# A four-layer graph attention network: masks of the second and fourth layer read from memory, fourth-layer projection a tile later

### What does this kernel compute?

```python
# layer 1 (layer 2 is of the same form, with a leaky ReLU)
h = relu(fa[:, :, None, :] + fb[:, None, :, :])
att = einsum('bijo,o->bij', h, W2) + where(adj > 0, 0.0, NEG_INF)
x = layernorm(x + einsum('bij,bjc->bic', softmax(att, -1), x))
...
# layer 4: eight heads
scores = einsum('bmhd,bnhd->bhmn', q, k) * scale + edge_bias[edges]
scores = where(edges > 0, leaky_relu(scores, 0.2), -1e9)
out = einsum('bhmn,bnhd->bmhd', softmax(scores, -1), v).reshape(b, m, h * d)
x = layernorm(x + out @ Wp + bp)
```

### What does the change do?

1. Layer 1 stores each mask, now bf16, in memory; for the tiles of layer 2 the SyncE queue loads the mask, and GpSimd makes none. An int32 tile of 512 KB is no longer loaded there, and a 256 KB one takes its place.
2. Layer 4 also loads its masks from memory, the first two at the end of layer 3; its GpSimd makes none.
3. In layer 4 the projection moves from the second gap of a tile's slot 2 to the first gap of slot 1, one tile later (three tiles behind instead of two). The query product moves from the second gap of slot 0 to that of slot 2. The 16 steps of the weighted sum are in six gaps (3, 3, 3, 2, 3, 2) and no longer in five (4, 3, 3, 3, 3). `OT` gets a second buffer, and the variance step on VectorE moves from slot 0 to slot 3.

```diff
@@ additive_layers
             for k in range(K):
-                if k >= 2:
+                if 2 <= k < M + 2:
                     sp.wait_ge(mask_ready, k - 1)
-                m = k % (nb * tiles)
-                sp.dma_start(adj_in[:, k % 2, :], adj[m * P:(m + 1) * P, :]).then_inc(adj_loaded[k % 2], 16)
+                    sp.dma_start(mask_rows[tile_rows(k - 2), :], mask[:, k % 2, :]).then_inc(mask_stored[k % 2], 16)
+                if k < M:
+                    sp.dma_start(adj_in[:, k % 2, :], adj[tile_rows(k), :]).then_inc(adj_loaded[k % 2], 16)
+                else:
+                    sp.wait_ge(min_ready, k - 1)
+                    sp.wait_ge(mask_stored[k % 2], 16 * (M // 2))
+                    sp.dma_start(mask[:, k % 2, :], mask_rows[tile_rows(k - M), :]).then_inc(mask_loaded[k % 2], 16)
...
                     gp.wait_ge(min_ready, k - 1)
+                    gp.wait_ge(mask_stored[k % 2], 16 * (k // 2))
...
-                    if i == 4:
+                    if i == 4 and k < M:
                         make_mask(k)
...
-                dve.wait_ge(mask_ready, k + 1)
+                if k < M:
+                    dve.wait_ge(mask_ready, k + 1)
+                else:
+                    dve.wait_ge(mask_loaded[k % 2], 16 * ((k - M) // 2 + 1))
@@ heads_layer
-        STEPS = {0: (0, 4), 1: (4, 7), 3: (7, 10), 4: (10, 13), 5: (13, 16)}
+        STEPS = {0: (0, 3), 1: (3, 6), 3: (6, 9), 4: (9, 11), 5: (11, 14), 6: (14, 16)}
...
-            if (r, gap) == (0, 1) and m + 1 < T:
+            if (r, gap) == (2, 1) and m + 1 < T:
                 return [("query", *divmod(m + 1, tiles))]
-            if (r, gap) == (2, 1) and 2 <= m < T + 2:
-                return [("project", *divmod(m - 2, tiles))]
+            if (r, gap) == (1, 0) and 3 <= m < T + 3:
+                return [("project", *divmod(m - 3, tiles))]
...
             def load(m):
-                sp.wait_ge(mask_ready, m)
-                sp.dma_start(adj_in, adj[m * P:(m + 1) * P, :]).then_inc(adj_loaded, 16)
+                sp.wait_ge(min_ready, HEADS * (m - 1))
+                sp.dma_start(mask[:, m % 2, :], mask_rows[m * P:(m + 1) * P, :]).then_inc(mask_loaded[m % 2], 16)
...
-            make_mask(0)
-            for m in range(T + 2):
-                if m + 1 < T:
-                    make_mask(m + 1)
-                if m >= 2:
-                    add_heads(m - 2)
-                    normalise(m - 2)
+            for m in range(T):
+                add_heads(m)
+                normalise(m)
...
-                if m >= 1:
-                    act.wait_ge(aux_made, done("project", *divmod(m - 1, tiles)))
+                if m >= 2:
+                    act.wait_ge(aux_made, done("project", *divmod(m - 2, tiles)))
...
-                if r == 0 and 3 <= m < T + 3:
+                if r == 3 and 3 <= m < T + 3:
                     deviations(m - 3)
@@ build
-                       mask=sg("a_mask", [P, 2, n]), ...
+                       mask=sg("a_mask", [P, 2, n], BF16), ...
-        adj_in3 = sb("adj_in3", [P, n], I32)
+        mask3 = sb("mask3", [P, 2, n], BF16)
-                       OT=sg("OT", [P, HEADS, P])[:, :, :], ...
+                       OT=sg("OT", [P, 2, HEADS, P]), ...
@@ column_layer
-            sp.dma_start(adj_in3, adj[0:P, :]).then_inc(adj_loaded3, 16)
+            for m in range(2):
+                sp.dma_start(mask3[:, m, :], mask_rows[m * P:(m + 1) * P, :]).then_inc(mask_loaded3[m], 16)
```

More of the change, by code:

```diff
@@ L47, with additive_layers @@
 ACT_AT = {(q, p, kind): i for i, (s, q, p, kind) in enumerate(ACT_UNITS)}
-def additive_layers(nc, adj, X, rest, later, w, buf, small, ident, nb, n):
+def additive_layers(nc, adj, mask_rows, X, rest, later, w, buf, small, ident, nb, n):
     tiles = n // P
@@ L56, in additive_layers @@
     K = G * tiles
+    M = nb * tiles
     BLO, BHI, BLOS, ALH, THI = buf["BLO"], buf["BHI"], buf["BLOS"], buf["ALH"], buf["THI"]
@@ L123, in additive_layers @@
         later_loaded = sem("later_loaded")
+        mask_stored, mask_loaded = ([sem(f"mask_{s}{i}") for i in range(2)] for s in ("stored", "loaded"))
         rest_loaded, mask_ready, min_ready, probs_ready = sem("rest_loaded"), sem("mask_ready"), sem("min_ready"), sem("probs_ready")
@@ L137, in _, with tile_rows @@
         def _(sp):
+            def tile_rows(m):
+                return slice(m * P, (m + 1) * P)
             for k in range(K):
-                if k >= 2:
+                if 2 <= k < M + 2:
                     sp.wait_ge(mask_ready, k - 1)
-                m = k % (nb * tiles)
-                sp.dma_start(adj_in[:, k % 2, :], adj[m * P:(m + 1) * P, :]).then_inc(adj_loaded[k % 2], 16)
+                    sp.dma_start(mask_rows[tile_rows(k - 2), :], mask[:, k % 2, :]).then_inc(mask_stored[k % 2], 16)
[5 more added lines that the diff above has]
+                    sp.dma_start(mask[:, k % 2, :], mask_rows[tile_rows(k - M), :]).then_inc(mask_loaded[k % 2], 16)
                 if k == 1:
@@ L581, with heads_layer @@
 HEAD_SLOPE = 0.2
-def heads_layer(nc, adj, out, w, X, buf, adj_loaded, small, ident, nb, n):
+def heads_layer(nc, mask_rows, out, w, X, buf, mask_loaded, small, ident, nb, n):
     tiles = n // P
@@ L591, in heads_layer @@
     Q, xT, bias, Xr, Zs = buf["Q"], buf["xT"], buf["bias"], buf["Xr"], buf["Z"]
-    adj_in, mask, ZT, OT, prod = buf["adj_in"], buf["mask"], buf["ZT"], buf["OT"], buf["prod"]
+    mask, ZT, OT, prod = buf["mask"], buf["ZT"], buf["OT"], buf["prod"]
     part, y, yn, den, low, rden = buf["part"], buf["y"], buf["yn"], buf["den"], buf["low"], buf["rden"]
@@ L601, in heads_layer @@
         psA = ctx.enter_context(nc.psum_tensor("m3A", [P, HALF], F32))
-        mask_ready, xr_loaded = sem("mask_ready"), sem("xr_loaded")
+        xr_loaded = sem("xr_loaded")
         scored, leaky_ready, min_ready, probs_ready, turned, weighed, o_out = (
@@ L658, in _ @@
             for m in range(T + 3):
-                if m + 1 < T:
+                if 1 <= m and m + 1 < T:
                     load(m + 1)
@@ L669, in _ @@
         def _(gp):
-            def make_mask(m):
-                gp.wait_ge(adj_loaded, 16 * (m + 1))
-                if m >= 2:
-                    gp.wait_ge(min_ready, HEADS * (m - 1))
-                gp.nop(nofuse=True)
-                gp.tensor_scalar(mask[:, m % 2, :], adj_in, NEG, -NEG, ALU.mult, ALU.add).then_inc(mask_ready, 1)
             def add_heads(m):
@@ L734, in aux @@
                     for h in range(HEADS):
-                        last = pe.matmul(psA[:, h * C:(h + 1) * C], OT[:, h, :], w["Wvp"][:, h, :],
+                        last = pe.matmul(psA[:, h * C:(h + 1) * C], OT[:, m % 2, h, :], w["Wvp"][:, h, :],
                                          start=True, stop=True)
@@ L806, in copy_o @@
                 act.wait_ge(weighed, m + 1)
-                if m >= 1:
-                    act.wait_ge(aux_made, done("project", *divmod(m - 1, tiles)))
-                act.activation(OT.rearrange("p h (a i) -> p a h i", i=32),
+                if m >= 2:
+                    act.wait_ge(aux_made, done("project", *divmod(m - 2, tiles)))
+                act.activation(OT[:, m % 2, :, :].rearrange("p h (a i) -> p a h i", i=32),
                                psO[:, :, 0:32 * HEADS].rearrange("p a (h i) -> p a h i", i=32), ACT.Copy).then_inc(o_out, 1)
@@ L828, in masked_min @@
                 if k % PAIRS == 0 and e == 0:
-                    dve.wait_ge(mask_ready, m + 1)
+                    dve.wait_ge(mask_loaded[m % 2], 16 * (m // 2 + 1))
                 if k >= 4:
@@ L941, in build @@
     adj = a["adj"]
+    mask_rows = nc.dram_tensor("mask_rows", (nb * n, n), BF16, kind="Internal").ap()
     with ExitStack() as ctx:
@@ L956, in build @@
                        hid_p=sg("a_hid_p", [P, RING_P, n]), hid_a=sg("a_hid_a", [P, RING_A, n]), adj_in=sg("a_adj_in", [P, 2, n], I32),
-                       mask=sg("a_mask", [P, 2, n]), Z=sg("a_Z", [P, n])[:, :], PT=sg("a_PT", [P, n]),
+                       mask=sg("a_mask", [P, 2, n], BF16), Z=sg("a_Z", [P, n])[:, :], PT=sg("a_PT", [P, n]),
                        OT=sg("a_OT", [P, tiles, P])[:, :, :], y=sg("a_y", [P, tiles * C])[:, :],
@@ L987, in build @@
             additive_constants(nc, w, raw)
-            additive_layers(nc, adj, X, x_rows(tiles, nb * tiles), later, w, buf, small, ident[:, :], nb, n)
+            additive_layers(nc, adj, mask_rows, X, x_rows(tiles, nb * tiles), later, w, buf, small, ident[:, :], nb, n)
         cur = 0
@@ L995, in build @@
                   scale=float(C) ** -0.5)
-        adj_in3 = sb("adj_in3", [P, n], I32)
-        adj_loaded3 = ctx.enter_context(nc.semaphore("m3adj_loaded"))
+        mask3 = sb("mask3", [P, 2, n], BF16)
+        mask_loaded3 = [ctx.enter_context(nc.semaphore(f"m3mask_loaded{i}")) for i in range(2)]
         with ExitStack() as l2:
@@ L1014, in build @@
```

(10 more changed lines are left out.)

### What does the profiler show before the change?

The page is one execution under the profiler, slowest core; times in us unless marked ns, Lnnn a source line. Parts: engine busy times, 40 slices in busy tenths (PEclk is TensorE's granted clock), DMA queues, the critical chain, the costliest instruction groups (busy, mean ns, idle before and its releaser), DMA issues. The chain is left out here.

```text
span 5225.9 us, 118915 instructions
## 1 busy us (share of the span) xinstructions
PE 4643.1 (89%) x48920; PEld 1850.1 (35%) x48920; DVE 4896.1 (94%) x5715; ACT 4792.8 (92%) x5793; POOL 3861.0 (74%) x3578
## 2 busy tenths in 40 slices
PE   7888888888888999989999999988799999999998
PEld 2222222222222223223232232334454554454554
DVE  7999999999999999999999999977699999999998
ACT  7999999999999999999999999969688888888887
POOL 8999999999999999999999999964122222222323
PEclk9999999999999999999999999989799999999999
DMA  1000000000000000000000000016211011101100
GB/s 44 21 21 21 21 17 21 21 21 21 17 22 21 21 21 21 21 17 21 21 21 21 17 21 21 21 32 189 72 35 32 28 36 32 35 28 36 32 28 16
DMA packets 144927, 155.32 MB, mean 30 GB/s; under 512 B 52294, under 2 KB 119622, under 8 KB 144390
## 3 DMA queue, kind: packets, MB, share of 16 engines
q1 hardware_dynamic: 143686, 147.65, 9.5%
q10 hardware_dynamic: 704, 0.07, 0.0%
HBM read 137.20 MB, written 2.10 MB: 27 GB/s over the span
## 5 line engine op out<-in xcount | busy, mean ns | idle before, releaser
L189 POOL TENSOR_SCALAR a_hid_p<-a_BLOS,a_PHI,a_PLO 128x1024 f32<-128x1024 f32 x2688 | 3153.6, 1197 | 82.8 <-PE apsS L315 70.2
L439 DVE SCALAR_TENSOR_TENSOR a_hid_p<-apsB,a_THI,a_hid_p 128x1024 f32<-128x1024 f32 x2560 | 3078.4, 1279 | 15.9 <-POOL a_hid_p L189 14.0
L315 PE MATMUL apsS<-a_hid_p,a_sel_high 128*32 128x512 f32 x10752 | 2647.9, 599 | 190.2 <-ACT a_hid_a L354 120.8
L315 PE MATMUL apsS<-a_hid_a,a_sel_high 128*32 128x512 f32 x6144 | 1925.2, 599 | 48.8 <-ACT a_hid_a L354 26.8
L315 PE MATMUL apsS<-a_hid_a,a_sel_low 128*32 128x512 f32 x5632 | 1685.0, 598 | 95.9 <-DVE a_hid_p L439 52.1
L354 ACT ACTIVATE a_hid_a<-a_BHI,a_ALH 128x1024 f32<-128x1024 f32 x1536 | 1696.1, 1149 | 0.0
L354 ACT ACTIVATE a_hid_a<-a_BLO,a_ALH 128x1024 f32<-128x1024 f32 x1408 | 1573.6, 1148 | 0.0
L315 PEld LDWEIGHTS apsS<-a_hid_p,a_sel_high 128*32 128x32 f32 x10752 | 584.7, 109 | 962.9 <-issue 551.6
L749 PE MATMUL m3S<-xT,Q 64*128 64x512 f32 x2048 | 596.8, 657 | 133.8 <-ACT x_even L793 90.4
L315 PEld LDWEIGHTS apsS<-a_hid_a,a_sel_high 128*32 128x32 f32 x6144 | 419.6, 109 | 564.3 <-issue 300.7
L315 PEld LDWEIGHTS apsS<-a_hid_a,a_sel_low 128*32 128x32 f32 x5632 | 376.1, 109 | 638.5 <-DVE a_hid_p L439 333.2
(11 more groups left out here) (184 smaller groups left out, 4059.0 us busy)
## 6 DMA issues: line engine op xcount, KB each, us to landing
a_adj_in<-adj SPq DMA_DIRECT2D x128, 512.0 KB, 3.4
adj_in<-adj SPq DMA_DIRECT2D x128, 512.0 KB, 3.8
Xr<-x_odd SPq DMA_DIRECT2D x128, 64.0 KB, 2.4
out<-yn SPq DMA_DIRECT2D x64, 32.0 KB, 1.5
x_even<-x SPq DMA_DIRECT2D x1, 256.0 KB, 2.8
wqT<-L_wqT SPq DMA_DIRECT2D x1, 130.0 KB, 4.2
wkT<-L_wkT SPq DMA_DIRECT2D x1, 130.0 KB, 4.2
wvT<-L_wvT SPq DMA_DIRECT2D x1, 130.0 KB, 4.3
```

The source lines that it names most:

```text
L189: gp.tensor_scalar(hid_p[:, at % RING_P, :], BLOS[:, g % 2, :], PHI[:, g % 2, m:m + 1], PLO[:, g % 2, m:m + 1], ALU.min, ALU.max).then_inc ...
L315: last = pe.matmul(psS[32 * q:32 * q + 32, h * HALF:(h + 1) * HALF], sel[:, 28 - 4 * p:60 - 4 * p], unit, start=s == 0 and layer == 0, sto ...
L439: dve.scalar_tensor_tensor(out=hid_p[:, at % RING_P, :], in0=psB[:, :], scalar=THI[:, g % 2, m:m + 1], in1=hid_p[:, at % RING_P, :], op0=A ...
```

### What were the times without the change?

| | us |
|---|---|
| time, median of 3 | 5223.71 |
| profiled execution, its own time | 5227.66 |
| its span in the trace | 5225.9 |
| busy TensorE / VectorE / ScalarE / GpSimd | 4643.1 / 4896.1 / 4792.8 / 3861.0 |
| L157 and its like in layers 1 and 2: wait of VectorE's L448 for the mask, 2000 to 3200 us | 4.3 |
| L749, 3650 to 5150 us: idle of TensorE before it | 129.0 |
| L842, the same stretch: idle of VectorE before its two groups | 53.1 and 25.8 |
| L675, the same stretch: 63 masks, one | 1.364 |

### Did it help?

Run time went down by 1.8%.

The kernel after takes 5131.05 us (median of 4 runs, 5129.59 to 5132.71) against 5225.05 us of the kernel before beside it (4 runs); the ratio is 0.9818, 95% interval 0.9806 to 0.9831. That is 94 us less, where 62 us were forecast. The time lies inside the forecast range of 5115 to 5205 us.

The account below looks back on a forecast made before the run. No engine is full in layer 4; the chain of waits runs over TensorE, then ScalarE, with a VectorE floor of 21.3 us a tile. 5223.7 - 58 (layer 4) - 4 (masks) = 5162 us, 8 times in 10 within 5115 to 5205 us.

Parts of the forecast that it names:

- the projection of 1.93 us leaves the chain of TensorE: Layer 4: projection moves under ScalarE's stretch, where TensorE has little to do, taking 1.93 us off TensorE's chain per tile.
- ScalarE's stretch: Layer 4, from 4318.1 us, before the scores at 4322.04: ScalarE makes leaky scores, exponentials and the copy of the sums.
- the query product of 1.1 us comes onto it: Layer 4: the moved query product, 8 matmuls, adds some 1.1 us to TensorE's chain; net 0.8 to 0.9 us less per tile.
- the average tile, 22.8 to 21.9 us: Layer 4: a tile should fall from 22.8 to about 21.9 us, 64 x 0.9 = 58 us in all.
- The slow clock: Layer 4: one first piece in two or three runs slow after the stall (3.60 against 1.91 us); filling may save part.
- The floor of VectorE: Layer 4: VectorE, whose work stays, sets a floor of 21.3 us per tile.
- the masks bring 4 us in layers 1 and 2: Layers 1 and 2: VectorE waited 4.3 us in 1200 us for GpSimd's mask; gain 0 to 10 us, say 4.
- GpSimd's mask in layer 4 is worth nothing: Layer 4: GpSimd is three quarters idle, so dropping its mask gains nothing.
- The way to end slower that was named: Layer 4: weighted sum ends one gap later, directly before ScalarE's copy, which waits; 0.5 us more per tile gives 5256 us.

### Why was the prediction right in direction and range, and a third too small?

**The main cause.** In layer 4 TensorE had a gap without work in each of the 64 tiles and then waited 1.98 us for ScalarE. The change moved the projection into that gap, together with the query product that shares its PSUM bank, and the 94 us have two parts. A tile in which TensorE kept the full clock took 21.23 us before and takes 20.54 us now, by estimate 44 us in 64 tiles. And TensorE's clock, which had often dropped behind the wait, now nearly always stays up: before, the first piece of the weighted sum ran slow in 38 of 63 tiles (mostly some 3.5 us instead of 1.98), and such a tile took 22.6 to 24.7 us; after, 7 of 251 pieces were slow. With the new order of layer 4 alone the kernel took 5121.7 us against 5226.1 us; with the masks from memory alone it took 5227.1 us, no change.

**That the projection of 1.93 us leaves the chain of TensorE, lies under ScalarE's stretch, and the query product of 1.1 us comes onto it, 0.8 to 0.9 us less a tile,** was right in mechanism and near in size: the 1.98 us wait is gone, TensorE's idle time in layer 4 fell from 133.0 to 74.4 us, and the full-speed tile became 0.69 us shorter. It stopped short of 0.8 because VectorE now sets the tile: where fewer of its minima met GpSimd, with the masks still made there, the common tiles took 20.13 to 20.37 us. The term that was mis-sized is that for the average tile, 22.8 to 21.9 us, 64 x 0.9 = 58 us. Layer 4 went from 1449.2 to 1355.0 us, which is 22.64 to 21.17 us a tile, 94.2 us. One thing was left out of the term, and one of its limits was wrong:

- *The slow clock.* The forecast saw the slow pieces, said that the filled gap may save part of them, and put nothing in the sum for it. By the estimate from the tiles it is the larger part, some 50 us. TensorE was at the half level of its clock for 157 us of layer 4 before and 58 us after, and its busy time there fell from 1316.2 to 1280.6 us. The Trainium skill, page "TensorE: Matmul & The Clock Gate", section "What's actually happening", says that "the default state is throttled, and activity releases the throttle"; the trace agrees in kind, as the slow matmuls stood behind the wait and nearly all went away with it.
- *The floor of VectorE.* The forecast held that VectorE's work stays and sets a floor of 21.3 us a tile, the busy time read from the trace. Its instructions stayed, and the floor did not: the busy time fell from 1353.2 to 1306.7 us in layer 4, to 20.4 us a tile, and the average tile ended at 21.17 us, below the supposed floor. Busy time held waiting in it: a masked minimum takes 1.20 us, and took 1.82 us on average in some 80 cases where it met GpSimd's mask conversion. VectorE is now busy 1306.7 of 1355.0 us (96%), and in a tile of 20.54 us it idles 0.23 us, TensorE 1.01 us: it is what binds those tiles.

**That the masks bring 4 us in layers 1 and 2** can't be told from nothing: the kernel with that part alone was not faster (ratio 1.0002, 0.9992 to 1.0011). GpSimd's busy time from 1600 to 3330 us fell from 1676 to 1618 us, VectorE's stayed (1684 and 1686 us), and the first scores of layer 4 came 1.0 us earlier; in the kernel whose layers 1 to 3 are those of before they came 4.6 us earlier, so this is scatter between runs. The reasoning held: a wait of 4.3 us in 1200 us is all that could be won, and the next waiting cause, TensorE, took its place.

**That GpSimd's mask in layer 4 is worth nothing** was right as to the time and wrong as to the reason. It was argued from GpSimd's idle time. In fact taking the conversions away took 47 us off VectorE's busy time even in the old order; they brought nothing because the chain ran over TensorE and ScalarE there. In the new order, where VectorE binds, one more conversion per tile on GpSimd that nobody waits for made the kernel 10.5 us longer (5141.6 against 5131.1 us, 6.3 us of it in layer 4). But the masks from memory did not pay there either: the new order with the masks still made on GpSimd took 5121.7 us and the full change 5131.1 us. Without the conversion GpSimd's head sums fell beside a masked minimum in 61 tiles, which then took 1.75 us; with it they did so in 24, while the conversions themselves mostly ran where they lengthened nothing. The traces bear out 8.8 us of the difference in layer 4 (1355.0 against 1346.2 us) and 11.3 us of VectorE's busy time, and the common tile of 20.54 us, with one long minimum each, against 20.13 to 20.37 us with none in 28 of 29. The intervals of the two ratios overlap, so the size is less sure than the sign in the traces.

**The way to end slower that was named**, the weighted sum ending right before ScalarE's copy and holding it up, did not come: ScalarE idled 0.0 us before 62 of its copies in layer 4, as before, and with the weighted sum back in its five old pieces the kernel took 5137.0 us, no faster than with the six (5131.1 us). The real danger was not named. The forecast priced the moved query product only as 1.1 us more on TensorE's chain. Its place is a condition of the gain: with the projection moved and the query product and the pieces left, the kernel took 5519.6 us, 294 us more than before, because the projection then waited 3.45 us for VectorE to empty the bank that both use, and TensorE's granted clock was 0.84 in layer 4. With the query product moved too it took 5137.0 us.

What stays open: how the 10.5 us of the added conversion divide beyond the 6.3 us seen in layer 4; whether another place for the head sums would win back what the kernel after lost to them; what the second buffer of the projection's input and the later variance step do by themselves; and why the clock dropped behind the wait in some tiles and not in others that had the same wait. None of these was tried.

### What carries over to other kernels?

Work moved into an engine's empty gap can pay for the wait and, on TensorE, for the slow matmuls behind it; count those too, by comparing tiles that ran at the full clock with those that did not. Before moving it, ask which buffer it shares with its new neighbour and when the engine that empties that buffer gets to it. And take a floor not from busy time but from the undisturbed duration of the operations: if the same operation has two durations in the trace, find out what it meets when it is long, since taking that neighbour away may only let the next one in.

### What did the runs show of the hardware?

VectorE's masked minimum, which reads scores and mask from SBUF, and GpSimd's conversions and large head sums, which read SBUF, did not share time; the later one waited. In the kernel before a conversion that takes 1.04 us alone took 2.06 us when it started just inside a minimum, and the next minimum 2.05 us instead of 1.20. In the kernel after, head sums took 1.64 instead of 0.72 us and the minimum behind them 1.75 us. Transposes with one SBUF input were 1.19 to 1.25 us in both kernels, also in the 61 cases of the kernel before beside a conversion, and the row minimum of layers 1 and 2, whose scores come from PSUM, kept to 1.21 to 1.23 us in all its 128 cases while GpSimd was busy nearly throughout. This is what the Trainium skill, page "SBUF — State Buffer", section "Who interferes with whom", states: a VectorE instruction with two SBUF inputs contends with a GpSimd instruction that reads SBUF, and with at most one SBUF input, outside the 2-port performance modes, there is no contention. It says that the one to start first holds the shared ports for its whole instruction and that the other fully blocks. The traces agree on these points for the conversions and the large head sums.

In the kernel before, TensorE waited 1.98 us in all but one of the tiles, after a gap without other work. In 38 of 63 tiles the first piece behind it was slow; the granted clock of such a stretch was 0.50 (1.2 of 2.4 GHz), and pieces took up to 3.71 instead of 1.98 us. In 24 others the first piece took its full-speed 1.98 us. Behind the wait of 3.45 us, 53 of 63 first pieces were slow.
